# A transformer chain on eight cores: the first row stage transposes its rounded and normalised tiles by DMA instead of on TensorE

## The chip, the cores and the metric

The kernel runs as one program on the 8 NeuronCores of one Trainium2 chip. Each core computes one element of the batch: 2048 rows of 1024 values. The metric is device time in microseconds (us) of the slowest core. A profiled execution also gives the span of each core from its first to its last instruction, and a trace of the slowest one.

## The reference, cut to what matters

Two transformer layers with the normalisation ahead. The stage that this document is about computes the end of layer 0 (output projection, residual, layer norm, a linear layer on values that are rounded in blocks of 32 to a 6-bit grid, residual) and the start of layer 1 (layer norm, projection of the values).

```python
def _layernorm(x, axis=-1, eps=1e-5):
    m = jnp.mean(x, axis=axis, keepdims=True)
    v = jnp.var(x, axis=axis, keepdims=True)
    return (x - m) / jnp.sqrt(v + eps)

# layer 0
x = x + _L0_attn_ref(_layernorm(x), ...)      # ends with: einsum('bse,fe->bsf', out, Wo) + bo
x = x + _L0_ffn_ref(_layernorm(x), weight, bias)
# layer 1
x = x + _L1_attn_ref(_layernorm(x), ...)      # starts with: Q, K, V = proj(Wq), proj(Wk), proj(Wv)
x = x + _L1_ffn_ref(_layernorm(x), w_gate, w_up, w_down)

def _mx_quantize(t, eps=1e-30):               # inside _L0_ffn_ref
    blocks = t.reshape(rows, K // 32, 32)
    scales = jnp.maximum(jnp.max(jnp.abs(blocks), axis=-1) / 7.5, eps)
    q = _nearest_on_grid(blocks / scales[..., None], _GRID)      # FP6 E2M3
    return (q, scales)
# out = (xq * xs) @ (wq * ws).T + bias
```

## The kernel before, in words

The program is a row of stages, each a block of five instruction streams (SyncE, written SP, for DMA issues; GpSimd or POOL; VectorE or DVE; ScalarE or ACT; TensorE or PE). A stage starts when all streams of the one before have ended. The stages are: attention heads of layer 0, the first row stage (`rows0`), heads of layer 1, a second row stage, and the last feed-forward layer. Only `rows0` is changed.

`rows0` handles 16 tiles of 128 rows. For tile t:

- SP loads x into one of five buffers `xt` (line 1009), and POOL adds the bias of the output projection to it (`out_bias`, L1030).
- PE projects the attention output, 16 matmuls in two halves of 512 columns, into one pair of PSUM banks, `po` (`out_project`, L1156). DVE adds it to `xt` (`out_add`, L1075) and takes the statistics for the layer norm (L98, L100).
- ACT makes the reciprocal deviation in four short instructions (L1103 to L1108) and writes the normalised tile `u32` (L1117).
- DVE rounds it (`quant`, L1056 to L1069): block maxima, the scale by two short instructions (L1058, L1060), the reciprocal, a product to 8 bits, and a product back to bf16 in `xqb`.
- PE transposes `xqb` in eight 128x128 blocks into the bank `pxq` (L1181), ACT copies that to `xqT` (L1135), and PE multiplies it by the layer's weight into the bank pair `pf` (L1204).
- POOL adds the second bias to `xt` (`ffn_bias`, L1034), DVE adds `pf` (`ffn_add`, L1084) and takes the statistics of the next norm. SP stores the tile (L1021).
- ACT writes the normalised tile to `ub` (L1145). PE transposes it into the bank `pu` (L1172), ACT copies that to `u_fm` (L1129), PE projects the values into `pv` (L1192), and ACT copies them out (L1125).

The order on every engine is written out by hand, and each engine works through its list in order. In turn t of its loop DVE does `quant(t)`, `out_add(t+1)`, `ffn_add(t-1)`. PE does the first half of `out_project(t+1)`, the transposes of `ub` for tile t-2, the second half of `out_project(t+1)`, the transposes of `xqb` for tile t, the value projection for tile t-2, and the product for tile t. The last has a wait that matters here, since there is one bank pair `pf`:

```python
pe.wait_ge(fa, t)      # ahead of the product for tile t: ffn_add(t-1) has read pf
```

SP stores tile t and loads tile t+4 behind it. The kernel has transposes by DMA in other stages, with a source in DRAM: eight for the weight `c_wf` at L593 and 22 for `c_wd` at L598 and L1468, each from 1024 rows of 128 bf16 values to 128 partitions of 1024.

Of the kernel before, what the change touches and what calls it, by code (L numbers as in the profile page):

```python
# [967 lines left out]
def rows0(nc, cm, dA, dC, x_d, y_d, stg, fb_d):  # L968
# [6 lines left out]
    def sem(name):  # L975
        return nc.alloc_semaphore("r0_" + name)

    attn, u_fm, v_all, eye, ones, wo = cm.attn, cm.u_fm, cm.v_all, cm.eye, cm.ones, cm.wo[0]
    NX = 5
    sb.at += 2 * NC * D  # L980
    wf, wv = cm.wf, sb("wv", [128, NC * D], BF16)
    bob, fbb = sb("bob", [128, D], F32), sb("fbb", [128, D], F32)
    qmul, qeps = sb("qmul", [128, 32], F32), sb("qeps", [128, 32], F32)
    lsta = sb("lsta", [128, 2 * 16], F32)
# [4 lines left out]
    xqb, xqT = [sb(f"xqb{i}", [128, D], BF16) for i in range(2)], [sb(f"xqT{i}", [128, D], BF16) for i in range(2)]  # L989
    ub = [sb(f"ub{i}", [128, D], BF16) for i in range(3)]  # L990
    assert sb.at <= cm.wo_at
    po, pf, pv = ps("po", [128, 1024]), ps("pf", [128, 1024]), ps("pv", [128, 1024])
    pxq, pu = ps("pxq", [128, 1024], BF16), ps("pu", [128, 1024], BF16)

# [3 lines left out]
    om, oa, mva, rsa, ua = sem("projected"), sem("added"), sem("mean_var"), sem("rstd"), sem("u")  # L998
    q, tq, cq = Tally(nc, "r0_quant"), sem("xq_transposed"), sem("xq_copied")
    xq = sem("quantised")  # L1000
    fm, fa, mvb, rsb, ubs = sem("ffn"), sem("ffn_added"), sem("mean_var1"), sem("rstd1"), sem("u1")
    tu, cu, vm, vc = sem("u1_transposed"), sem("u1_copied"), sem("v_projected"), sem("v_copied")
    small = Tally(nc, "r0_scalar_steps")

    def sync_r0(sp):
        def load(t):
            if t >= NX:
                sp.wait_ge(st[t % NX], 16 * (t // NX))
            sp.dma_start(out=xt[t % NX][:], in_=x_d.ap()[t * 128:(t + 1) * 128, :]).then_inc(x_in[t % NX], 16)

        load(0)
        sp.dma_start(out=bob[:], in_=dA["bo_row"].ap().broadcast_to([128, D])).then_inc(bo_in, 16)
        load(1)
        sp.dma_start(out=fbb[:], in_=fb_d.ap().broadcast_to([128, D])).then_inc(fb_in, 16)
        load(2)
        load(3)
        for t in range(NT):
            sp.wait_ge(fa, t + 1)
            if t >= 1:
                sp.wait_ge(ubs, t)  # L1020
            sp.dma_start(out=y_d.ap()[t * 128:(t + 1) * 128, :], in_=xt[t % NX][:]).then_inc(st[t % NX], 16)  # L1021
            if t + 4 < NT:
                load(t + 4)
        for i in range(NX):
            sp.wait_ge(st[i], 16 * len(range(i, NT, NX)))
# [22 lines left out]
    def vector_r0(v):  # L1048
        def quant(t):
# [7 lines left out]
            v.wait_ge(q.sem, q.n)  # L1057
            v.tensor_tensor(bm[:, 32:64], bm[:, 0:32], qmul[:], ALU.mult).then_inc(q.sem, q.up())  # L1058
            v.wait_ge(q.sem, q.n)
            v.tensor_tensor(bm[:, 32:64], bm[:, 32:64], qeps[:], ALU.max).then_inc(q.sem, q.up())  # L1060
            v.wait_ge(q.sem, q.n)
# [5 lines left out]
            if t >= 2:  # L1067
                v.wait_ge(tq, t - 1)
            v.tensor_tensor(xqb[t % 2][:].rearrange("p (n i) -> p n i", i=32), q3,  # L1069
                            bm[:, 32:64].unsqueeze(2).broadcast_to([128, 32, 32]), ALU.mult).then_inc(xq, 1)  # L1070

        def out_add(t):
            v.wait_ge(xo, t + 1)
            v.wait_ge(om, t + 1)
            v.tensor_add(xt[t % NX][:], po[:], xt[t % NX][:]).then_inc(oa, 1)  # L1075
            v.wait_ge(oa, t + 1)
            if t >= 2:
                v.wait_ge(ua, t - 1)
            layer_norm_stats(v, xt[t % NX], lsta, (t % 2) * 16, cm.bn, mva)
# [7 lines left out]

        v.memset(qmul[:], 2.0 ** 6 / 7.5).then_inc(q_set, 1)
        v.memset(qeps[:], 2.0 ** 6 * 1e-30).then_inc(q_set, 1)
        v.wait_ge(q_set, 2)  # L1090
        out_add(0)
        for t in range(NT + 1):
            if t < NT:
                quant(t)
            if t + 1 < NT:
                out_add(t + 1)
            if t:
                ffn_add(t - 1)

    def scalar_r0(s):  # L1100
# [19 lines left out]
        u(0)  # L1120
        for t in range(NT + 3):
            if 3 <= t:
                k = t - 3
                s.wait_ge(vm, k + 1)
                s.activation(out=v_all[:, k * D:(k + 1) * D], in_=pv[:], func=AF.Copy).then_inc(vc, 1)  # L1125
            if 2 <= t < NT + 2:
                k = t - 2
                s.wait_ge(tu, k + 1)
                s.activation(out=u_fm[:].rearrange("p (c w) -> p c w", c=NC)[:, :, k * 128:(k + 1) * 128],  # L1129
                             in_=pu[:].rearrange("p (c w) -> p c w", c=NC), func=AF.Copy).then_inc(cu, 1)  # L1130
            if t < NT:
                s.wait_ge(tq, t + 1)
                if t >= 2:
                    s.wait_ge(fm, t - 1)
                s.activation(out=xqT[t % 2][:], in_=pxq[:], func=AF.Copy).then_inc(cq, 1)  # L1135
            if t + 1 < NT:
                u(t + 1)
            if 1 <= t <= NT:
                k, c = t - 1, (t - 1) * 16
                s.wait_ge(mvb, k + 1)  # L1140
                rstd(lstb, c, rsb)
                s.wait_ge(rsb, k + 1)
                if k >= 3:
                    s.wait_ge(tu, k - 2)
                s.activation(out=ub[k % 3][:], in_=xt[k % NX][:], func=AF.Identity, scale=lstb[:, c + 14:c + 15],  # L1145
                             bias=lstb[:, c + 15:c + 16]).then_inc(ubs, 1)

    def tensor_r0(pe):
        def out_project(t, fs):
            fsl = slice(fs * 512, (fs + 1) * 512)  # L1150
            if t == 0 and fs == 0:
                pe.wait_ge(cm.wo_in[0], 16)
            if t and fs == 0:
                pe.wait_ge(oa, t)
            for g in range(NHP):
                inst = pe.matmul(po[:, fsl], attn[:, g * T + t * 128:g * T + (t + 1) * 128],  # L1156
                                 wo[:, g * D + fs * 512:g * D + (fs + 1) * 512], start=(g == 0), stop=(g == NHP - 1))
            if fs:
                inst.then_inc(om, 1)

        out_project(0, 0)
        out_project(0, 1)
        for t in range(NT + 2):
            if t + 1 < NT:
                out_project(t + 1, 0)
            if 2 <= t:
                k = t - 2
                pe.wait_ge(ubs, k + 1)
                if k:
                    pe.wait_ge(cu, k)  # L1170
                for c in range(NC):
                    inst = pe.transpose(pu[:, c * 128:(c + 1) * 128], ub[k % 3][:, c * 128:(c + 1) * 128], eye[:])  # L1172
                inst.then_inc(tu, 1)
            if t + 1 < NT:
                out_project(t + 1, 1)
            if t < NT:
                pe.wait_ge(xq, t + 1)
                if t:
                    pe.wait_ge(cq, t)
                for c in range(NC):  # L1180
                    inst = pe.transpose(pxq[:, c * 128:(c + 1) * 128], xqb[t % 2][:, c * 128:(c + 1) * 128], eye[:])  # L1181
                inst.then_inc(tq, 1)
            if 2 <= t:
                k = t - 2
                pe.wait_ge(cu, k + 1)
                if k == 0:
                    pe.wait_ge(wv_in, 16)
                else:
                    pe.wait_ge(vc, k)
                for fs in range(2):  # L1190
                    for c in range(NC):
                        inst = pe.matmul(pv[:, fs * 512:(fs + 1) * 512], u_fm[:, c * T + k * 128:c * T + (k + 1) * 128],  # L1192
                                         wv[:, c * D + fs * 512:c * D + (fs + 1) * 512], start=(c == 0), stop=(c == NC - 1))
                inst.then_inc(vm, 1)
            if t < NT:
                pe.wait_ge(cq, t + 1)
                if t == 0:
                    pe.wait_ge(cm.wf_in, 16 * NC)
                else:
                    pe.wait_ge(fa, t)  # L1200
                for fs in range(2):
                    fsl = slice(fs * 512, (fs + 1) * 512)
                    for c in range(NC):
                        inst = pe.matmul(pf[:, fsl], xqT[t % 2][:, c * 128:(c + 1) * 128],  # L1204
                                         wf[:, c * D + fs * 512:c * D + (fs + 1) * 512], start=(c == 0), stop=(c == NC - 1))
                inst.then_inc(fm, 1)

# [615 lines left out]
```

## Time and profile before

| | us |
|---|---|
| median of 3 runs | 2192.57 |
| the three runs | 2185.66, 2192.57, 2375.39 |
| the profiled execution's own time | 2189.27 |
| its span on the slowest core (core 4) | 2187.7 |
| spans of the eight cores | 2173.4 to 2187.7 |
| PE busy in the span | 1992.4 (91%) |
| DVE busy | 1774.5 (81%) |
| ACT busy | 1492.6 (68%) |
| POOL busy | 935.7 (43%) |

The median is 3.3 us above the profiled execution. The first row stage's PE work starts at 696.1 us and the next stage's at 919.8 us of the span, so the stage takes about a tenth of the time. In the rows below, times at the start of a timeline's row are microseconds from the start of the span, and "idle before" is the time in which the engine did nothing ahead of that instruction, with what ended it.

### The profile page before, as it was taken

To read this page: it belongs to the slowest core of one execution; us is meant where nothing else is said; L and a number is where in the kernel's file an instruction comes from. 1 tells how busy PE (TensorE), PEld (TensorE's weight loads), DVE (VectorE), ACT (ScalarE), POOL (GpSimd) and SP (SyncE) were. 2 spreads that over 40 slices of the span, in tenths; PEclk is the share of its full clock that TensorE was granted. 3 is DMA by queue.
4 is the path that set the end of the run, shared out by engine and by line. 5 is a ranking of instruction groups with operands and counts; after the bars stand their busy time and mean duration, and the time that the engine had idled before them with its cause. 6 is when DMAs were issued, how large, how long until landed. Compare 5 with 4: busy or idle time off the path is not lost. (4 is left out here: it accounts for less than half of the span.)

```text
span 2187.7 us, 44321 instructions; the slowest of 8 cores (2173.4 to 2187.7 us)
## 1 busy us (share of the span) xinstructions
PE 1992.4 (91%) x13472; PEld 849.3 (39%) x13472; DVE 1774.5 (81%) x2435; ACT 1492.6 (68%) x1858; POOL 935.7 (43%) x742
## 2 busy tenths in 40 slices
PE   4999999999996799899999999998875999999998
PEld 2444444444432344433323333322432454454544
DVE  4569999998886788479888999991756999999996
ACT  4478888888895456479989999998653444444443
POOL 0076666665661343123233232321323555555553
PEclk9999999999998999999999999998987999999999
DMA  8512102220352322133335443323675010111000
GB/s 176 159 11 53 28 27 53 43 43 12 58 59 52 104 81 94 66 70 93 97 102 133 124 124 99 104 81 68 227 218 138 21 39 21 40 40 40 30 21 30
DMA packets 120611, 168.33 MB, mean 77 GB/s; under 512 B 71824, under 2 KB 75920, under 8 KB 120256
## 3 DMA queue, kind: packets, MB, share of 16 engines
q1 hardware_dynamic: 82912, 148.72, 22.6%
q0 software_dynamic: 37472, 16.78, 6.6%
q8 instruction: 118, 1.93, 0.4%
q14 instruction: 109, 0.89, 0.2%
HBM read 130.74 MB, written 43.65 MB: 80 GB/s over the span
## 5 line engine op out<-in xcount | busy, mean ns | idle before, releaser
L840 ACT ACTIVATE a_ebf<-a_psS 128x1024 bf16<-128x1024 f32 x512 | 502.7, 1029 | 30.4 <-PE a_psS L925 13.6
L935 PE MATMUL a_pA<-a_ebf,c_v_all 128*64 128x512 bf16 x1024 | 397.3, 388 | 0.3 <-ACT a_ebf L840 0.3
L936 PE MATMUL a_pA<-a_ebf,c_v_all 128*64 128x512 bf16 x1024 | 397.4, 388 | 0.0
L940 PE MATMUL a_pB<-a_ebf,c_ones 128*64 128x512 bf16 x1024 | 390.0, 381 | 4.4 <-DVE a_lsum L681 3.7
L941 PE MATMUL a_pB<-a_ebf,c_ones 128*64 128x512 bf16 x1024 | 390.2, 381 | 0.0
L713 DVE TENSOR_TENSOR a_msk<-a_psS,a_emask 128x1024 f32<-128x1024 f32 x256 | 311.2, 1216 | 76.7 <-PE a_psS L925 45.3
L881 PE MATMUL a_pj<-c_u_fm,c_wqk 128*64 128x512 bf16 x960 | 321.9, 393 | 12.3 <-DVE a_kb L694 8.1
L294 POOL TENSOR_TENSOR p_wqb<-p_q,p_scale 128x1024 bf16<-128x1024 bf16 (+1 forms) x76 | 152.8, 2027 | 421.0 <-DVE p_q L285 420.9
L924 PE MATMUL a_psS<-a_qb,a_kb 64*128 64x512 bf16 x768 | 295.8, 385 | 38.3 <-ACT a_ebf L840 22.7
L883 PE MATMUL a_pj<-c_u_fm,c_wqk 128*64 128x512 bf16 x960 | 322.3, 393 | 0.0
L837 ACT ACTIVATE a_ebf<-a_psS 128x1024 bf16<-128x1024 f32 x256 | 262.2, 1024 | 67.9 <-PE a_psS L919 66.9
L925 PE MATMUL a_psS<-a_qb,a_kb 64*128 64x512 bf16 x768 | 298.2, 388 | 0.0
L834 ACT ACTIVATE a_ebf<-a_msk 128x1024 bf16<-128x1024 f32 x256 | 268.3, 1048 | 1.1 <-DVE a_msk L713 1.0
L1636 ACT ACTIVATE f_a<-f_y 128x512 bf16<-128x512 f32 (+1 forms) x128 | 77.0, 602 | 225.1 <-POOL f_y L1492 225.1
L1492 POOL TENSOR_TENSOR f_y<-f_src,f_bm 128x512 f32<-128x512 f32 (+1 forms) x128 | 128.8, 1007 | 228.9 <-DVE f_bm L1576 224.5
L924 PEld LDWEIGHTS a_psS<-a_qb,a_kb 64*128 64x128 bf16 x768 | 70.9, 92 | 360.2 <-issue 360.2
L499 POOL TENSOR_TENSOR a_kfar<-a_kb,a_fac 64x512 bf16<-64x512 bf16 x128 | 156.4, 1222 | 92.7 <-ACT a_kb L769 81.0
L1714 PE MATMUL f_pg<-f_wgT,f_xqT 128*128 128x512 bf16 (+1 forms) x768 | 169.6, 364 | 1.5 <-ACT f_xqT L1660 0.8
L1735 PE MATMUL f_pd<-c_wd,f_hqT 128*128 128x512 bf16 x704 | 170.4, 384 | 0.0
L1720 PE MATMUL f_pu<-f_wuT,f_xqT 128*128 128x512 bf16 (+1 forms) x768 | 168.8, 363 | 0.7 <-DVE f_src L1553 0.7
L881 PEld LDWEIGHTS a_pj<-c_u_fm,c_wqk 128*64 128x64 bf16 x960 | 102.0, 109 | 164.2 <-issue 118.1
L919 PE MATMUL a_psS<-a_qfar,a_kfar 128*64 128x512 bf16 x1024 | 154.2, 380 | 1.0 <-ACT a_ebf L837 0.4
(172 smaller groups left out, 4090.4 us busy)
## 6 DMA issues: line engine op xcount, KB each, us to landing
xs<-r_xt SPq DMA_DIRECT2D x30, 512.0 KB, 3.9
r_xt<-xs SPq DMA_DIRECT2D x30, 512.0 KB, 4.3
p_wch<-f_wd SPq DMA_DIRECT2D x32, 352.0 KB, 4.1
p_wch<-f_wg SPq DMA_DIRECT2D x22, 512.0 KB, 5.3
p_wch<-f_wu SPq DMA_DIRECT2D x22, 512.0 KB, 4.3
r_xt<-x SPq DMA_DIRECT2D x16, 512.0 KB, 4.1
y<-r_xt SPq DMA_DIRECT2D x16, 512.0 KB, 2.6
a_emask<-a_gtab SPq DMA_DIRECT2D x16, 480.0 KB, 7.1
```

What stands on the lines that cost most here:

```text
L713: v.tensor_tensor(m3, p3, e3, ALU.mult).then_inc(mk, 1)
L834: s.activation(out=ebf[g % NE][:], in_=msk[(nears(g) - 1) % NM][:], func=AF.Exp).then_inc(ex, 1)
L837: s.activation(out=ebf[g % NE][:], in_=psS[g % 2][:], func=AF.Exp).then_inc(ex, 1)
L840: s.activation(out=ebf[g % NE][:], in_=psS[g % 2][:], func=AF.Exp, scale=np.float32(0.125)).then_inc(ex, 1)
L881: pe.matmul(pqk(i)[0:64, :], wqk[hp % 2][:, w0:w0 + 64], u, start=(c == 0), stop=(c == NC - 1), tile_position=(0, 0))
L883: inst = pe.matmul(pqk(i)[64:128, :], wqk[hp % 2][:, w0 + 64:w0 + 128], u, start=(c == 0), stop=(c == NC - 1), tile_position=(0, 64))
L924: pe.matmul(psS[g % 2][:, 0:512], k[0:64, ksl], q[0:64, qsl], start=True, stop=True, tile_position=(0, 0))
L925: pe.matmul(psS[g % 2][:, 512:1024], k[64:128, ksl], q[64:128, qsl], start=True, stop=True, tile_position=(64, 0)).then_inc(sc, 1)
L935: pe.matmul(pA[b % 2][0:64, :], v_all[:, vb:vb + 64], e[:, 0:512], start=first, stop=last, tile_position=(0, 0))
L936: pe.matmul(pA[b % 2][64:128, :], v_all[:, vb + 64:vb + 128], e[:, 512:1024], start=first, stop=last, tile_position=(0, 64))
L940: pe.matmul(pB[0:64, :], ones[:, 0:64], e[:, 0:512], start=first, stop=last, tile_position=(0, 0))
L941: pe.matmul(pB[64:128, :], ones[:, 0:64], e[:, 512:1024], start=first, stop=last, tile_position=(0, 64)).then_inc(pvd, 1)
```

## The change

Both transposes leave PE, and both copies of their results leave ACT. SP issues a DMA transpose from SBUF to SBUF for each: `xqb` to `xqT` (`turn_xq`), `ub` to its columns of `u_fm` (`turn_u`). The two banks that this frees (`pxq`, `pu`) become a second bank pair for the output projection, so `out_project(t)` waits for the `out_add` of two tiles before. The order gets deeper: `ffn_add` on DVE runs two tiles behind `quant` and not one, the product on PE one turn behind, the value projection four turns behind. The scale takes one DVE instruction instead of two. SP loads tile t+2 in turn t, behind both transposes (tile t+4 behind the store before), and stores tile t-2 last; five tiles are loaded ahead of the loop, four before.

```diff
-    po, pf, pv = ps("po", [128, 1024]), ps("pf", [128, 1024]), ps("pv", [128, 1024])
-    pxq, pu = ps("pxq", [128, 1024], BF16), ps("pu", [128, 1024], BF16)
+    po, pf, pv = [ps(f"po{i}", [128, 1024]) for i in range(2)], ps("pf", [128, 1024]), ps("pv", [128, 1024])
...
-        for t in range(NT):
+        load(4)
+
+        def turn_xq(t):
+            sp.wait_ge(xq, t + 1)
+            if t >= 2:
+                sp.wait_ge(fm, t - 1)
+            sp.dma_start(out=xqT[t % 2][:].rearrange("p (c i) -> p c i", c=NC),
+                         in_=xqb[t % 2][:].rearrange("p (c i) -> p c i", c=NC), transpose=True).then_inc(xq_turned[t % 2], 16)
+
+        def turn_u(t):
+            sp.wait_ge(ubs, t + 1)
+            sp.dma_start(out=u_fm[:].rearrange("p (c w) -> p c w", c=NC)[:, :, t * 128:(t + 1) * 128],
+                         in_=ub[t % NU][:].rearrange("p (c i) -> p c i", c=NC), transpose=True).then_inc(u_turned[t % NU], 16)
+
+        def store(t):
             sp.wait_ge(fa, t + 1)
-            if t >= 1:
-                sp.wait_ge(ubs, t)
             sp.dma_start(out=y_d.ap()[t * 128:(t + 1) * 128, :], in_=xt[t % NX][:]).then_inc(st[t % NX], 16)
-            if t + 4 < NT:
-                load(t + 4)
+
+        for t in range(NT + 3):
+            if t < NT:
+                turn_xq(t)
+            if 3 <= t:
+                turn_u(t - 3)
+                if t + 2 < NT:
+                    load(t + 2)
+            if 2 <= t < NT + 2:
+                store(t - 2)
...
-            v.tensor_tensor(bm[:, 32:64], bm[:, 0:32], qmul[:], ALU.mult).then_inc(q.sem, q.up())
-            v.wait_ge(q.sem, q.n)
-            v.tensor_tensor(bm[:, 32:64], bm[:, 32:64], qeps[:], ALU.max).then_inc(q.sem, q.up())
+            v.scalar_tensor_tensor(out=bm[:, 32:64], in0=bm[:, 0:32], scalar=2.0 ** 6 / 7.5, in1=qeps[:],
+                                   op0=ALU.mult, op1=ALU.max).then_inc(q.sem, q.up())
...
-        for t in range(NT + 1):
+        for t in range(NT + 2):
             if t < NT:
                 quant(t)
             if t + 1 < NT:
                 out_add(t + 1)
-            if t:
-                ffn_add(t - 1)
+            if t >= 2:
+                ffn_add(t - 2)
...
+        for t in range(NT + 4):
+            if t + 1 < NT:
+                u(t + 1)
+            if t >= 4:
+                k = t - 4
                 s.wait_ge(vm, k + 1)
                 s.activation(out=v_all[:, k * D:(k + 1) * D], in_=pv[:], func=AF.Copy).then_inc(vc, 1)
             if 2 <= t < NT + 2:
...
-            if t and fs == 0:
-                pe.wait_ge(oa, t)
+            if t >= 2 and fs == 0:
+                pe.wait_ge(oa, t - 1)
...
+        def v_project(k):
+            pe.wait_ge(u_turned[k % NU], 16 * (k // NU + 1))
...
+        def ffn_project(t):
+            pe.wait_ge(xq_turned[t % 2], 16 * (t // 2 + 1))
+            if t == 0:
+                pe.wait_ge(cm.wf_in, 16 * NC)
+            else:
+                pe.wait_ge(fa, t)
...
         out_project(0, 0)
         out_project(0, 1)
-        for t in range(NT + 2):
+        for t in range(NT + 4):
             if t + 1 < NT:
                 out_project(t + 1, 0)
...
                 out_project(t + 1, 1)
...
+            if t >= 4:
+                v_project(t - 4)
+            if 1 <= t <= NT:
+                ffn_project(t - 1)
```

## Rows read from the trace of the kernel before

**Rows 1.** Busy times by stretch: start, two inner stretches (us, engines, PE clock, DMA share)

```profile
696.00:720.00 24.00, 11.43 (x40) 4.33 (x40) 7.96 (x13) 3.40 (x6) 6.77 (x5) 0.78 0.94 200
760.00:900.00 140.00, 131.45 (x738) 63.79 (x737) 115.12 (x167) 84.99 (x152) 51.44 (x22) 0.99 0.24 85
```

**Rows 2.** Waits from 740 to 880: who waited for whom, us in total, times, longest

```profile
DVE r_xt L1075 <- PE r_po L1156: 12.3, 12, 1.1
```

**Rows 3.** Timeline of one turn: start us, us, engine line, out<-in, [idle before]

```profile
802.86 1.23 DVE L1075 TENSOR_TENSOR r_xt<-r_po,r_xt 128x1024 f32<-128x1024 f32 x1 [1.11 <-PE r_po L1156]
...
805.82 1.22 DVE L1084 TENSOR_TENSOR r_xt<-r_pf,r_xt 128x1024 f32<-128x1024 f32 x1
...
807.18 3.61 PE L1204 MATMUL r_pf<-c_wf,r_xqT 128*128 128x512 bf16 x16 [0.53 <-DVE r_xt L1084]
...
810.02 0.19 DVE L1058 TENSOR_TENSOR r_bm<-r_bm,r_qmul 128x32 f32<-128x32 f32 x1
...
810.32 0.19 DVE L1060 TENSOR_TENSOR r_bm<-r_bm,r_qeps 128x32 f32<-128x32 f32 x1
...
810.63 1.89 PE L1156 MATMUL r_po<-c_wo,c_attn 128*128 128x512 bf16 x8
...
812.36 0.61 PE L1172 MATMUL r_pu<-c_eye,r_ub 128*128 128x128 bf16 x8
...
812.81 1.89 PE L1156 MATMUL r_po<-c_wo,c_attn 128*128 128x512 bf16 x8
...
814.80 1.23 DVE L1075 TENSOR_TENSOR r_xt<-r_po,r_xt 128x1024 f32<-128x1024 f32 x1 [0.76 <-PE r_po L1156]
```

**Rows 4.** Timeline of the first turns

```profile
719.18 1.22 DVE L1075 TENSOR_TENSOR r_xt<-r_po,r_xt 128x1024 f32<-128x1024 f32 x1
...
721.45 6.18 PE L1204 MATMUL r_pf<-c_wf,r_xqT 128*128 128x512 bf16 x16 [1.38 <-ACT r_xqT L1135]
...
725.10 1.22 DVE L1056 TENSOR_REDUCE r_bm<-r_u 128x32 f32<-128x1024 f32 x1 [3.00 <-ACT r_u L1117]
...
731.18 1.22 DVE L1075 TENSOR_TENSOR r_xt<-r_po,r_xt 128x1024 f32<-128x1024 f32 x1 [1.16 <-PE r_po L1156]
```

**Rows 5.** Timeline of the end of the stage

```profile
896.10 1.22 DVE L1069 TENSOR_TENSOR r_xqb<-r_q,r_bm 128x1024 bf16<-128x1024 fp8e4 x1 [0.17 <-DVE r_q L1064]
...
906.87 1.23 DVE L1084 TENSOR_TENSOR r_xt<-r_pf,r_xt 128x1024 f32<-128x1024 f32 x1 [6.72 <-PE r_pf L1204]
...
911.11 1.24 ACT L1145 ACTIVATE r_ub<-r_xt,c_lst 128x1024 bf16<-128x1024 f32 x1
...
914.59 3.61 PE L1192 MATMUL r_pv<-r_wv,c_u_fm 128*128 128x512 bf16 x16 [1.37 <-ACT c_u_fm L1129]
...
919.77 0.38 PE L881 MATMUL a_pj<-c_u_fm,c_wqk 128*64 128x512 bf16 x1 [1.57 <-PEq L1208]
```

**Rows 6.** The DMA transposes of the other stages: issue ns min/median/max; SP's timeline

```profile
L593 SPq DMA_TRANSPOSE c_wf<-f_stg x8: 1263/2560/4957, 620.3 to 639.4; - x8
DMA to landing us min/median/max: 4.7/7.4/12.1
...
L598 SPq DMA_TRANSPOSE c_wd<-f_stg_dn x9: 1219/1321/3891, 1182.8 to 1245.6; - x9
DMA to landing us min/median/max: 3.3/5.2/8.1
...
620.26 21.70 SPq L593 DMA_TRANSPOSE c_wf<-f_stg  x8
...
1658.50 22.32 SPq L1468 DMA_TRANSPOSE c_wd<-f_stg_dn  x13
```

**Rows 7.** Loads behind a transpose (1182 to 1249): issue ns, then issue to landing

```profile
L224 SPq DMA_DIRECT2D p_wch<-f_wg x10: 383/530/532, 1184.3 to 1248.0; - x10
...
DMA to landing us min/median/max: 4.9/5.4/7.6
```

**Rows 8.** POOL's bias add, by line: count, busy, mean ns

```profile
L1030 POOL TENSOR_TENSOR r_xt<-r_xt,r_bob 128x1024 f32<-128x1024 f32 x16 | 37.7, 2354 | 8.1 <-DMA r_bob<-a_bo_row 7.2 <-DMA r_xt<-x 0.9
```

More of the change, by code:

```diff
@@ L978, in rows0 @@
     attn, u_fm, v_all, eye, ones, wo = cm.attn, cm.u_fm, cm.v_all, cm.eye, cm.ones, cm.wo[0]
-    NX = 5
+    NX, NU = 5, 3
     sb.at += 2 * NC * D
@@ L982, in rows0 @@
     bob, fbb = sb("bob", [128, D], F32), sb("fbb", [128, D], F32)
-    qmul, qeps = sb("qmul", [128, 32], F32), sb("qeps", [128, 32], F32)
+    qeps = sb("qeps", [128, 32], F32)
     lsta = sb("lsta", [128, 2 * 16], F32)
@@ L989, in rows0 @@
     xqb, xqT = [sb(f"xqb{i}", [128, D], BF16) for i in range(2)], [sb(f"xqT{i}", [128, D], BF16) for i in range(2)]
-    ub = [sb(f"ub{i}", [128, D], BF16) for i in range(3)]
+    ub = [sb(f"ub{i}", [128, D], BF16) for i in range(NU)]
     assert sb.at <= cm.wo_at
-    po, pf, pv = ps("po", [128, 1024]), ps("pf", [128, 1024]), ps("pv", [128, 1024])
-    pxq, pu = ps("pxq", [128, 1024], BF16), ps("pu", [128, 1024], BF16)
+    po, pf, pv = [ps(f"po{i}", [128, 1024]) for i in range(2)], ps("pf", [128, 1024]), ps("pv", [128, 1024])
     wv_in, bo_in, fb_in, q_set = sem("wv_in"), sem("bo_in"), sem("fb_in"), sem("quant_consts_set")
@@ L998, in rows0 @@
     om, oa, mva, rsa, ua = sem("projected"), sem("added"), sem("mean_var"), sem("rstd"), sem("u")
-    q, tq, cq = Tally(nc, "r0_quant"), sem("xq_transposed"), sem("xq_copied")
+    q = Tally(nc, "r0_quant")
+    xq_turned, u_turned = [sem(f"xq_turned{i}") for i in range(2)], [sem(f"u1_turned{i}") for i in range(NU)]
     xq = sem("quantised")
     fm, fa, mvb, rsb, ubs = sem("ffn"), sem("ffn_added"), sem("mean_var1"), sem("rstd1"), sem("u1")
-    tu, cu, vm, vc = sem("u1_transposed"), sem("u1_copied"), sem("v_projected"), sem("v_copied")
+    vm, vc = sem("v_projected"), sem("v_copied")
     small = Tally(nc, "r0_scalar_steps")
@@ L1067, in quant @@
             if t >= 2:
-                v.wait_ge(tq, t - 1)
+                v.wait_ge(xq_turned[t % 2], 16 * (t // 2))
             v.tensor_tensor(xqb[t % 2][:].rearrange("p (n i) -> p n i", i=32), q3,
@@ L1074, in out_add @@
             v.wait_ge(om, t + 1)
-            v.tensor_add(xt[t % NX][:], po[:], xt[t % NX][:]).then_inc(oa, 1)
+            v.tensor_add(xt[t % NX][:], po[t % 2][:], xt[t % NX][:]).then_inc(oa, 1)
             v.wait_ge(oa, t + 1)
@@ L1086, in ffn_add @@
             layer_norm_stats(v, xt[k % NX], lstb, k * 16, cm.bn, mvb)
-        v.memset(qmul[:], 2.0 ** 6 / 7.5).then_inc(q_set, 1)
         v.memset(qeps[:], 2.0 ** 6 * 1e-30).then_inc(q_set, 1)
-        v.wait_ge(q_set, 2)
+        v.wait_ge(q_set, 1)
         out_add(0)
-        for t in range(NT + 1):
+        for t in range(NT + 2):
             if t < NT:
@@ L1120, in scalar_r0 @@
         u(0)
-        for t in range(NT + 3):
-            if 3 <= t:
-                k = t - 3
+        for t in range(NT + 4):
[3 more added lines that the diff above has]
+                k = t - 4
                 s.wait_ge(vm, k + 1)
@@ L1126, in scalar_r0 @@
             if 2 <= t < NT + 2:
[L1127 to L1139, printed above, removed]
+                k, c = t - 2, (t - 2) * 16
                 s.wait_ge(mvb, k + 1)
@@ L1142, in scalar_r0 @@
                 s.wait_ge(rsb, k + 1)
-                if k >= 3:
-                    s.wait_ge(tu, k - 2)
-                s.activation(out=ub[k % 3][:], in_=xt[k % NX][:], func=AF.Identity, scale=lstb[:, c + 14:c + 15],
+                if k >= NU:
+                    s.wait_ge(u_turned[k % NU], 16 * (k // NU))
+                s.activation(out=ub[k % NU][:], in_=xt[k % NX][:], func=AF.Identity, scale=lstb[:, c + 14:c + 15],
                              bias=lstb[:, c + 15:c + 16]).then_inc(ubs, 1)
@@ L1152, in out_project @@
                 pe.wait_ge(cm.wo_in[0], 16)
-            if t and fs == 0:
-                pe.wait_ge(oa, t)
+            if t >= 2 and fs == 0:
+                pe.wait_ge(oa, t - 1)
             for g in range(NHP):
-                inst = pe.matmul(po[:, fsl], attn[:, g * T + t * 128:g * T + (t + 1) * 128],
+                inst = pe.matmul(po[t % 2][:, fsl], attn[:, g * T + t * 128:g * T + (t + 1) * 128],
                                  wo[:, g * D + fs * 512:g * D + (fs + 1) * 512], start=(g == 0), stop=(g == NHP - 1))
@@ L1159, in out_project @@
                 inst.then_inc(om, 1)
+        def v_project(k):
+            pe.wait_ge(u_turned[k % NU], 16 * (k // NU + 1))
+            if k == 0:
+                pe.wait_ge(wv_in, 16)
+            else:
+                pe.wait_ge(vc, k)
+            for fs in range(2):
+                for c in range(NC):
+                    inst = pe.matmul(pv[:, fs * 512:(fs + 1) * 512], u_fm[:, c * T + k * 128:c * T + (k + 1) * 128],
+                                     wv[:, c * D + fs * 512:c * D + (fs + 1) * 512], start=(c == 0), stop=(c == NC - 1))
+            inst.then_inc(vm, 1)
@@ new lines, in ffn_project @@
+        def ffn_project(t):
+            pe.wait_ge(xq_turned[t % 2], 16 * (t // 2 + 1))
+            if t == 0:
+                pe.wait_ge(cm.wf_in, 16 * NC)
+            else:
+                pe.wait_ge(fa, t)
+            for fs in range(2):
+                fsl = slice(fs * 512, (fs + 1) * 512)
+                for c in range(NC):
+                    inst = pe.matmul(pf[:, fsl], xqT[t % 2][:, c * 128:(c + 1) * 128],
+                                     wf[:, c * D + fs * 512:c * D + (fs + 1) * 512], start=(c == 0), stop=(c == NC - 1))
+            inst.then_inc(fm, 1)
@@ L1161, in tensor_r0 @@
         out_project(0, 0)
         out_project(0, 1)
-        for t in range(NT + 2):
+        for t in range(NT + 4):
             if t + 1 < NT:
                 out_project(t + 1, 0)
[L1166 to L1174, printed above, removed]
-                out_project(t + 1, 1)
[L1176 to L1206, printed above, removed]
```

## The prediction

> **What bounds the stage now.** I read the busy times by stretch first, to see whether one engine is full. In the inner 140 us of the stage PE is busy for 131.5, DVE for 115.1, ACT for 85.0, and the clock granted to PE is 0.99 [rows 1]. PE looks like the bound, so the waits come next: DVE waits for the output projection in each of 12 turns, 12.3 us in all or 1.03 a turn [rows 2], and in the timeline PE waits 0.53 for DVE's `ffn_add` in the same turn [rows 3]. Two engines that wait for each other every turn are held by a loop that runs through both. The timeline gives it [rows 3], and it closes:
>
> - `out_add` starts 802.86, `ffn_add` starts 805.82: 2.96 (the add, two statistics, the aggregate)
> - `ffn_add` itself 1.22, then 0.14 until the product starts at 807.18
> - product to the first half of the next `out_project`: 3.45 (810.63)
> - first half 1.73 (812.36), transposes of `ub` 0.45 (812.81), second half 1.89 (814.70)
> - 0.10 to the next `out_add` at 814.80
>
> The sum is 11.94, which is the turn. Only one of the two transpose groups (0.45) lies on this loop; the other stands behind `out_project`, where PE later waits anyway.
>
> **What the change does to the turn.** The decisive question is whether the loop is cut. The new `ffn_project(t-1)` still waits for `ffn_add(t-2)`, as there is one pair `pf`; `out_project(t+2)` stands behind that product in PE's list; `out_add(t+2)` needs it, and `ffn_add(t-1)` stands behind `out_add(t+2)` in DVE's list. That is the same loop once a turn, one tile older at one end. The second bank pair lifts a wait of `out_project` that was never the last one, so it is worth nothing: PE can't get past the product. What goes is the 0.45: **11.94 becomes 11.49**.
>
> The engines' own floors lie below. DVE: 11.94 less its wait 1.03, less one short instruction (810.02 to 810.32, so 0.30) [rows 3], is 10.61. PE: 11.94 less 0.53 and two transpose groups of 0.45 is 10.51. ACT loses two copies a turn and was busy 61% [rows 1], so that is worth nothing. In the new turn DVE waits 0.88 for the projection; this wait also swallows the 0.30 of the shorter scale.
>
> **The DMA queue.** A turn now moves two transposes beside one load and one store. Before, the DMA engines were 24% busy [rows 1], 2.9 us of a turn. Nothing before transposes from SBUF. The nearest rows are transposes of the same size from DRAM: 13 issued in 22.32 us, 1.72 each; 8 in 21.70, 2.71 each, with other traffic [rows 6]. With 1.72 the queue is full for 6.3 of 11.49 us, with 2.71 for 8.3. It fits, unless a source in SBUF costs over 4.3 each. I take 1.72: rows 6 have it with nothing else on the queue but two loads, and the stage's other traffic is light.
>
> Who waits for the queue? SP's list in turn t is `turn_xq(t)`, `turn_u(t-3)`, `load(t+2)`, `store(t-2)`. The transposes have room: the product of a tile comes about 16.7 us after its `quant` ended (11.49 + 0.88 + 2.96 + 1.22 + 0.14), and the value projection some 12 us after its transpose can be issued, against landings of at most 12.1 [rows 6]. The load has little. It was four tiles ahead; now it is issued only behind `quant(t)` and both transposes, and `out_add(t+2)` needs it, with POOL's bias add of 2.35 [rows 8], after 11.49 + 0.88 = 12.37 us. The chain: issues of 1.32 [rows 6] and, with one transpose ahead, about 2.0, between the median 1.32 and the greatest 3.89; the load's landing 5.4, median of loads behind a transpose [rows 7]; 2.35; five hand-overs of 0.1, as at 814.70. That is 11.6 of 12.37: **hidden, with 0.8 us to spare**. When it isn't, two turns take this chain plus DVE's 10.61, so half of each us beyond 12.37 is paid in every turn.
>
> **Start.** `out_add(1)` comes 0.30 earlier. In the next two turns DVE has no `ffn_add`; it waits for ACT instead: from 719.18 to the next `quant` at 725.10 is 5.92, and `quant` is 4.92 (to 731.18 less the wait 1.16) less 0.30 [rows 4]. 10.54 a turn for 12.0 and 11.95: 2.9 saved. Against that, PE has no value projection before turn 4. It idles some 8 us ahead of the second product, and 4.6 of each turn (11.49 less two times 3.45) around the third. Ahead of 721.45 it had worked little, and those 16 matmuls took 6.18 [rows 4] and not 3.61 [rows 3], in a stretch with a granted clock of 0.78 [rows 1]: the lower of the two levels, 1.2 GHz, for most of them. I charge 2.57 twice, +5.1; the bounds are none and three times.
>
> **Middle.** 12 turns by -0.45: -5.4. The last `quant` ends 0.30 earlier. So before the end: -0.3 - 2.9 - 5.4 - 0.3 + 5.1 = -3.8.
>
> **End.** Before, the last `quant` ends at 897.32 and the next stage's PE starts at 919.77, 22.45 later [rows 5]. In the new order there stand behind the last `quant`: `ffn_add(13)` 1.3, the product of tile 14 (ends at 5.1), the value projection of tile 12 (8.5), the product of tile 15 (12.1), `ffn_add(15)` from 12.2, `ub` 4.24 + 1.24 later (906.87 to 911.11 [rows 5]) at 17.7, its transpose by DMA, and from the value projection to the next stage 5.18 (914.59 to 919.77). For the transpose I take 4.2, between the least landing 3.3 and the median 5.2, since the queue is nearly empty [rows 6]. Together with hand-overs 27.2: +4.75. The bounds are +3.8 and, with 7.4 and a slow last projection (2.57), +10.5.
>
> **Sum.** -3.8 + 4.75 = +1.0 on the profiled execution's 2189.3, so 2190.3. The median of the runs shown is 3.3 above that execution, and another run 3.6 below it; I say **2191 us: no change**. Two per cent, 44 us, is about what a measurement of this kernel can tell from no change.
>
> **Rivals.**
> - *The load comes late* (0.28). For it: only 0.8 us of room, and the greatest landing behind a transpose is 7.6 [rows 7]. Against: landings in the inner stage would have to be worse than the median. With issues at the rate of the eight, 2.71 each, and 7.6, the chain is 15.9, the turn (15.9 + 10.61) / 2 = 13.25, 13 turns cost +23 on the forecast: 2214.
> - *A transpose from SBUF holds the queue* (0.15), the way to slower. Price by the worst rows: 4.96 held twice and a landing of 12.1 [rows 6] make the chain 24.9 and the turn 17.7, 13 turns +81: 2272. It decides from a turn of 14.8 on, a chain of 19.0, that is 4.3 us held by each. Against it: the median hold is 1.3 for nine of them and the 13 average 1.72. For it: no row has this source. The Trainium skill ("VectorE: DVE Perf Modes", The three transpose paths) speaks for this side: it gives 1309 ns for one 128x128 block by DMA and advises TensorE for such a block where PSUM will do. Eight blocks in a row would be 10.5 us, two tiles 21 a turn, and the estimate by it 16 x (21 - 11.94) = +145: 2335. The trace speaks against blocks in a row, as eight of them took 1.72 to 2.71 us [rows 6]; from SBUF no run here shows it.
> - *The best case* (0.15): PE's clock stays up in the start, the last transpose lands in 3.3. -8.9 + 3.8 = -5: 2184. For it: in the start the projection of tile 2 or 3 keeps PE at work beside the product. It can't go further, as the loop holds.
> - *Forecast* (0.42), -3 to +10 around it: 2186 to 2200.
>
> **Numbers.** Faster by over 2% would need a turn under 9 us, below both floors: 0.01. Slower by over 2% is the second rival: 0.15. The rest, 0.84, is within. The range goes from 2180 (best case, less the spread of the runs) to 2225 (a late load at its price, and a margin); it leaves out the second rival and little else.
>
> **What will show it.** Turns from `out_add` to `out_add`: 11.5 if the loop holds, 13 if the load is late (then DVE or POOL waits for a DMA of `xt`), 15 and more if transposes fill the queue (DMA share near 1). DVE's `out_add` waits 0.9 for PE. The first three products: 6.2 or 3.6. From the last `quant` to the next stage: 27. I am wrong on the loop if PE's projection runs ahead of `out_add` by more than a product, or if the turn falls to 10.6.

## The result and the profile after

The changed kernel takes 2197.4 us (median of 13 runs) against 2192.3 (13 runs beside them). The ratio is 1.0027, with a 95% interval of 1.0017 to 1.0038: **about 6 us slower**, small, but the whole interval lies above 1. The comparison leaves out disturbed runs, which is why it differs a little from the ratio of the medians. The profiled execution has a span of 2193.5 us on its slowest core, core 1 (core 4 before).

From PE's first product of the stage to PE's first of the next stage it was 223.7 us; now it is 928.36 - 697.00 = 231.4. The 7.7 more divide up as follows, from `out_add` to `out_add`:

| us | before | forecast | after |
|---|---|---|---|
| PE's first product to the first `out_add` | 11.45 | 11.45 | 10.99 |
| turn 1 | 11.64 | 11.34 | 11.36 |
| turns 2 and 3 | 23.95 | 21.1 | 20.80 |
| turns 4 and 5 | 23.89 | 28.1 | 27.84 |
| turns 6 to 15, mean of one | 11.95 | 11.49 | 12.28 |
| the last `out_add` to the end of the last `quant` | 10.83 | 10.53 | 10.55 |
| last `quant` to the next stage | 22.45 | 27.2 | 27.04 |

Every row of the forecast is within 0.5 us except the inner turns. There the loop shows once as foreseen, in turn 7, and then something adds some 0.8 us to a turn. Timeline of the changed kernel, DVE's `out_add`, two early turns: start, duration, engine and line, idle before:

```profile
779.84 1.23 DVE L1094 TENSOR_TENSOR r_xt<-r_po,r_xt 128x1024 f32<-128x1024 f32 x1 [0.96 <-PE r_po L1164]
...
791.34 1.22 DVE L1094 TENSOR_TENSOR r_xt<-r_po,r_xt 128x1024 f32<-128x1024 f32 x1 [0.41 <-PE r_po L1164]
```

11.50, with DVE waiting for PE's projection, as in [rows 3]. Two turns later (same view, with POOL and PE):

```profile
803.10 1.22 DVE L1094 TENSOR_TENSOR r_xt<-r_po,r_xt 128x1024 f32<-128x1024 f32 x1
...
807.42 3.61 PE L1190 MATMUL r_pf<-c_wf,r_xqT 128*128 128x512 bf16 x16 [1.23 <-DVE r_xt L1103]
...
809.93 2.35 POOL L1050 TENSOR_TENSOR r_xt<-r_xt,r_bob 128x1024 f32<-128x1024 f32 x1 [4.25 <-DMA r_xt<-x]
...
810.26 2.07 DVE L1078 SCALAR_TENSOR_TENSOR r_bm<-r_bm,r_qeps 128x32 f32<-128x32 f32 x1
812.44 0.35 DVE L1081 RECIPROCAL r_bm<-r_bm 128x32 f32<-128x32 f32 x1
...
815.44 1.22 DVE L1094 TENSOR_TENSOR r_xt<-r_po,r_xt 128x1024 f32<-128x1024 f32 x1
```

The turn is 12.34, and DVE's wait for PE is gone; PE waits 1.23 for DVE instead of 0.53. The one short instruction that replaced two of 0.19 [rows 3] lasts 2.07. It ends at 812.33, and POOL's bias add at 812.28. That add had waited for the load of its tile (4.25 us), which has just landed. DVE's scale in the stage, by line (count, busy, mean ns), and the same line's least, median and greatest duration:

```profile
L1078 DVE SCALAR_TENSOR_TENSOR r_bm<-r_bm,r_qeps 128x32 f32<-128x32 f32 x16 | 17.8, 1115 | 2.0 <-DVE r_bm L1076 0.5
...
L1078 DVE SCALAR_TENSOR_TENSOR r_bm<-r_bm,r_qeps x16: 192/1119/2106, 716.1 to 897.9; 128x32 f32<-128x32 f32 x16
```

In nine of the sixteen it is long, 0.75 to 2.11, and each of these nine ends 0.05 or 0.06 us after POOL's add. The profile books this wait as the instruction's own duration, so no view of waits shows it. What does is a mean of 1115 ns beside a least value of 192.

Most of these turns follow from it to 0.02 us. DVE's own work in a turn is 10.45 (measured below, in e5), and the scale here is held for 2.07 - 0.19 = 1.88: 12.33, and the turn is 12.34. Turn 8, with a scale of 1.49, would be 11.75 and is 11.76. In turn 7 the scale lasts 0.75, and that is still hidden in the wait for PE (0.41 of it is left, in the second row above). The last turn, 13.55, has a second cause on top: a product that ran largely at the lower clock, 5.30 us for 3.61 (the granted clock from 882 to 887 us is 0.66).

```profile
881.91 5.30 PE L1190 MATMUL r_pf<-c_wf,r_xqT 128*128 128x512 bf16 x16 [2.05 <-DVE r_xt L1103]
```

The DMA queue behaved better than any row before. Issue and landing of the transposes from SBUF, and of the loads from 740 to 880:

```profile
L1023 SPq DMA_TRANSPOSE r_xqT<-r_xqb x16: 1219/1229/2224, 719.5 to 901.5; - x16
...
DMA to landing us min/median/max: 2.7/2.9/7.9
...
r_xt<-x SPq DMA_DIRECT2D x10, 512.0 KB, 3.8
r_xqT<-r_xqb SPq DMA_TRANSPOSE x12, 2.9
c_u_fm<-r_ub SPq DMA_TRANSPOSE x11, 2.8
```

### The profile page after: what moved, and what is told of

Its sections match the earlier page's. It is cut to its first block and busy times, and to the rows that moved or that the text cites. A ratio compares the mean times of both kernels' runs of the same rounds, so it can differ in the third digit from the quotient of the medians.

```text
span 2193.5 us, 43698 instructions; the slowest of 8 cores (2174.7 to 2193.5 us)
## 1 busy us (share of the span) xinstructions
PE 1981.3 (90%) x13216; PEld 834.2 (38%) x13216; DVE 1785.3 (81%) x2418; ACT 1459.1 (67%) x1826; POOL 935.5 (43%) x742
## 3 DMA queue, kind: packets, MB, share of 16 engines
q1 hardware_dynamic: 116704, 157.11, 24.8%
```

## The experiments

### First set: what stretches the short instruction

There are three theories. A: a DVE instruction with two inputs in SBUF can't run beside a POOL instruction that reads SBUF. B: this one opcode can't. C: the transposes' traffic slows it.

**e1_two_ops**, the two instructions back in the changed kernel:

```diff
-            v.scalar_tensor_tensor(out=bm[:, 32:64], in0=bm[:, 0:32], scalar=2.0 ** 6 / 7.5, in1=qeps[:],
-                                   op0=ALU.mult, op1=ALU.max).then_inc(q.sem, q.up())
+            v.tensor_tensor(bm[:, 32:64], bm[:, 0:32], qmul[:], ALU.mult).then_inc(q.sem, q.up())
+            v.wait_ge(q.sem, q.n)
+            v.tensor_tensor(bm[:, 32:64], bm[:, 32:64], qeps[:], ALU.max).then_inc(q.sem, q.up())
```

> The changed kernel with the scale made by two TENSOR_TENSORs again. In the changed kernel the one SCALAR_TENSOR_TENSOR that replaced them lasts 1.9 to 2.1 us in most inner turns instead of 0.19, and ends when POOL's output-bias add ends; the turns are 12.3 and not the 11.5 of the loop. Theory B (it is this opcode that can't run beside POOL's add): both short instructions take 0.19 each, turns 11.5, the stage about 8 us shorter than in the changed kernel, ratio to the kernel before 0.998 to 1.000. Theory A (any DVE instruction with two inputs in SBUF waits for a POOL instruction that reads SBUF): the first of the two lasts as long as the one did, turns 12.3 to 12.6, ratio 1.003 to 1.005. Theory C (the transposes' traffic slows a short DVE instruction): as A, but with the ends not at POOL's ends.

Measured: ratio 1.0040 (1.0025 to 1.0056), turns 12.3 to 13.2 from turn 7 on, a little above what I gave for A. Timeline of e1, two turns:

```profile
835.78 0.19 DVE L1078 TENSOR_TENSOR r_bm<-r_bm,r_qmul 128x32 f32<-128x32 f32 x1
835.86 2.36 POOL L1050 TENSOR_TENSOR r_xt<-r_xt,r_bob 128x1024 f32<-128x1024 f32 x1 [5.19 <-DMA r_xt<-x]
836.08 2.19 DVE L1080 TENSOR_TENSOR r_bm<-r_bm,r_qeps 128x32 f32<-128x32 f32 x1
...
848.96 2.35 POOL L1050 TENSOR_TENSOR r_xt<-r_xt,r_bob 128x1024 f32<-128x1024 f32 x1 [5.01 <-DMA r_xt<-x]
849.12 0.35 DVE L1082 RECIPROCAL r_bm<-r_bm 128x32 f32<-128x32 f32 x1
849.58 2.82 DVE L1084 TENSOR_TENSOR r_q<-r_u,r_bm 128x1024 fp8e4<-128x1024 f32 x1
```

Theory B falls. Theory A's mechanism shows, though not always at the first of the two, as I had it. Whichever instruction with two SBUF inputs comes up while POOL's add runs is held to that add's end: a TENSOR_TENSOR in one turn, in the next the product to 8 bits (2.82 and not 1.23). The reciprocal, with one input, runs beside POOL in its usual 0.35.

**e2_one_input**, one instruction with one input: `v.tensor_scalar(bm[:, 32:64], bm[:, 0:32], 2.0 ** 6 / 7.5, 2.0 ** 6 * 1e-30, ALU.mult, ALU.max)`.

> The changed kernel with the scale made by one TENSOR_SCALAR (factor and floor as immediates, one input in SBUF). Theories A and B: it does not wait for POOL, lasts 0.2 to 0.3 us, turns 11.5, 8 us less than the changed kernel, ratio 0.998 to 1.000. Theory C: it is as slow as the one it replaces, ratio 1.003.

Measured: 1.0016 (1.0002 to 1.0030). Both theories' number was a miss: turns 6 to 15 sum to 122.8, as in the changed kernel. The wait went to the next instruction with two inputs. The timeline of e2 has this, and in its first two rows one case that doesn't fit theory A as I put it:

```profile
785.15 2.35 POOL L1050 TENSOR_TENSOR r_xt<-r_xt,r_bob 128x1024 f32<-128x1024 f32 x1 [4.56 <-DMA r_xt<-x]
...
786.23 1.31 DVE L1078 TENSOR_SCALAR r_bm<-r_bm 128x32 f32<-128x32 f32 x1
...
835.75 2.36 POOL L1050 TENSOR_TENSOR r_xt<-r_xt,r_bob 128x1024 f32<-128x1024 f32 x1 [5.30 <-DMA r_xt<-x]
835.77 3.42 DVE L1083 TENSOR_TENSOR r_q<-r_u,r_bm 128x1024 fp8e4<-128x1024 f32 x1
...
848.41 1.22 DVE L1083 TENSOR_TENSOR r_q<-r_u,r_bm 128x1024 fp8e4<-128x1024 f32 x1
848.62 3.22 POOL L1050 TENSOR_TENSOR r_xt<-r_xt,r_bob 128x1024 f32<-128x1024 f32 x1 [5.52 <-DMA r_xt<-x]
849.81 3.11 DVE L1088 TENSOR_TENSOR r_xqb<-r_q,r_bm 128x1024 bf16<-128x1024 fp8e4 x1 [0.17 <-DVE r_q L1083]
```

In the last of these turns (848.41) DVE came first, and POOL's add took 3.22 instead of 2.35: who comes first runs, and the other waits for its end.

The TENSOR_SCALAR has one input, and yet it took 1.31 for 0.18 and ended at 787.54, POOL's add at 787.50. In the 15 other turns it took 0.18, but in all of them it had started before POOL's add, or ran with none beside it. So the only time that it came up during the add it was held too. e2 doesn't show that one input is enough to be free of POOL; which instructions with one input are held isn't settled here.

**e3_load_first**, the same two-input instruction, but POOL's add moved off it:

```diff
+            if 3 <= t and t + 2 < NT:
+                sp.wait_ge(ubs, t - 2)
+                load(t + 2)
             if t < NT:
                 turn_xq(t)
             if 3 <= t:
                 turn_u(t - 3)
-                if t + 2 < NT:
-                    load(t + 2)
```

> The changed kernel with SP's load of tile t+2 ahead of both transposes of turn t (behind a wait for the normalised tile t-3). The SCALAR_TENSOR_TENSOR stays. POOL's output-bias add then starts some 4 to 6 us earlier in the turn, behind the other bias add. Theories A and B: no overlap is left, the instruction takes 0.19, turns 11.5, ratio 0.998 to 1.000. Theory C, or a load that is late in any case: no change on the changed kernel, 1.003.

Measured: 0.9982 (0.9972 to 0.9993), some 10 us less than the changed kernel. Timeline of e3:

```profile
823.91 1.23 DVE L1095 TENSOR_TENSOR r_xt<-r_po,r_xt 128x1024 f32<-128x1024 f32 x1 [0.61 <-PE r_po L1165]
825.75 2.36 POOL L1051 TENSOR_TENSOR r_xt<-r_xt,r_bob 128x1024 f32<-128x1024 f32 x1
...
831.08 0.19 DVE L1079 SCALAR_TENSOR_TENSOR r_bm<-r_bm,r_qeps 128x32 f32<-128x32 f32 x1
835.41 1.23 DVE L1095 TENSOR_TENSOR r_xt<-r_po,r_xt 128x1024 f32<-128x1024 f32 x1 [0.96 <-PE r_po L1165]
```

Eight turns in a row are 11.50, and all sixteen scales last 0.19. The same transposes ran beside them, so theory C falls too. What stands is **theory A, too narrow by one case**: an instruction with two SBUF inputs is held by POOL's add and holds it. It is shown by moving POOL's add with DVE's instruction unchanged, and by changing the instruction with POOL's add unmoved. Two inputs are enough for it; the TENSOR_SCALAR of e2 says that they aren't always needed.

**e4_fused_alone**, the one instruction in the kernel before.

> The kernel before with the one SCALAR_TENSOR_TENSOR alone. There POOL's two adds have ended 3 us or more before the scale is made. Theories A and B: 0.19 us, hidden in DVE's wait for PE's projection, turns 11.94, ratio 0.9995 to 1.0005. If the instruction is slow by itself: 1.007 or more.

Measured: 0.9984 (0.9969 to 1.0000), all sixteen at 0.19, inner turns 11.95. The instruction is innocent, and its 0.30 are hidden. The interval allows a small gain that neither theory has; its profiled stage was hardly shorter (223.3 us against 223.7), so I draw nothing from it.

### Second set: which part is worth what

Theory L says the inner turn is the loop over the one pair `pf`.

**e5_pf_pairs**, e3 with the second bank pair given to the product; every `pf` and `po` is changed to match:

```diff
-    po, pf, pv = [ps(f"po{i}", [128, 1024]) for i in range(2)], ps("pf", [128, 1024]), ps("pv", [128, 1024])
+    po, pf, pv = ps("po", [128, 1024]), [ps(f"pf{i}", [128, 1024]) for i in range(2)], ps("pv", [128, 1024])
...
-            if t >= 2 and fs == 0:
-                pe.wait_ge(oa, t - 1)
+            if t and fs == 0:
+                pe.wait_ge(oa, t)
...
-            else:
-                pe.wait_ge(fa, t)
+            elif t >= 2:
+                pe.wait_ge(fa, t - 1)
```

> The changed kernel with the load first and the second bank pair given to the product (pf) and not to the output projection (po). Theory L (the turn of 11.50 is the loop over the one pf: ffn_add, product, output projection, out_add): product t waits for ffn_add(t-2), the loop is cut, the turn falls to DVE's own work, 10.6 to 10.7, and the second product of the start no longer waits for the first ffn_add; 10 to 13 us less than with the load first alone, ratio to the kernel before 0.992 to 0.994. Rival M (11.50 is set by PE's or DVE's own work, or by the DMA queue): turns stay at 11.5, ratio 0.998.

Measured: 0.9904 (0.9884 to 0.9924), median 2169.6 against 2190.4: **faster than the kernel before, and so than the changed one, by about 1%**. Two `out_add` of e5:

```profile
822.14 1.22 DVE L1095 TENSOR_TENSOR r_xt<-r_po,r_xt 128x1024 f32<-128x1024 f32 x1
...
832.60 1.22 DVE L1095 TENSOR_TENSOR r_xt<-r_po,r_xt 128x1024 f32<-128x1024 f32 x1
```

The turn is 10.46, with no wait: DVE's own work. The loop is cut. Turns 4 and 5 are 10.45 as well: the second product no longer waits for the first `ffn_add`, and none of the products into `pf` is at the lower clock (3.6 us each; the granted clock from 720 to 760 is 0.94, in the changed kernel 0.67). The pair that the change gave to `po` was of no use there.

**e6_u_only**, one part alone in the kernel before: `ub` transposed by DMA, the rest as it was. Its SP list begins turn t with

```diff
+            if t:
+                turn_u(t - 1)
             sp.wait_ge(fa, t + 1)
```

and the transposes into `pu`, their copies and `pu` are gone.

> The kernel before with one part of the change alone: the normalised tile ub is transposed by SyncE's DMA, the rounded one still on PE, order and depth as before, one pair po. Theory L: the 0.45 us of these transposes leave the loop, 11.94 becomes 11.49, 15 turns give -6.8, the end is 0.9 longer, ratio 0.997 to 0.998, the same gain as the whole change with the load first. Rival: the DMA, landed some 3 us behind ub, comes later than the value projection wants it (room about 0), turns 11.7 to 11.9, ratio 0.999 to 1.000.

Measured: 0.9982 (0.9970 to 0.9994), the same ratio as the whole change with the load first. The inner turns are 11.50: one transpose group, 0.45, is all that the loop held. With one pair `po` here and two in e3 the turn is the same, so the second is worth nothing. The profiled stage as a whole shows no gain (224.1 us against 223.7): turns 2 and 3 are 12.45 and 13.90, with a product of 6.02, and the end took some back too. The last value projection of e6:

```profile
913.61 6.35 PE L1186 MATMUL r_pv<-r_wv,c_u_fm 128*128 128x512 bf16 x16 [5.60 <-DMA c_u_fm<-r_ub]
```

6.35 instead of 3.61 [rows 5], after 5.6 us without work: the lower clock.

**e7_pairs_not_deep** and **e8_not_deep**: `ffn_add(t-1)` in turn t as before the change, the value projection three turns behind, SP's turn is `turn_xq(t)`, `store(t-1)`, `load(t+3)`, `turn_u(t-1)`; e7 has two pairs `pf`, e8 two pairs `po`.

```diff
-            if t >= 4:
-                v_project(t - 4)
-            if 1 <= t <= NT:
-                ffn_project(t - 1)
+            if t >= 3:
+                v_project(t - 3)
+            if t < NT:
+                ffn_project(t)
```

> Both transposes by DMA, bank pairs for the product, and ffn_add one tile behind as in the kernel before (value projection three turns behind); the load of tile t+3 behind the store of tile t-1, so POOL's adds end before quant starts. Theory L: turns of 10.6 to 10.8, no cold products in the start, from the last quant to the next stage 21 and not 27: ratio 0.990 to 0.993. Rival: with the product of tile t waiting for its transpose (3.1 us behind quant) PE's list is too full, turns 11.0 to 11.5, ratio 0.994 to 0.997.

> As the last, but with the bank pairs left to the output projection as in the change: it tells what the deeper order costs. Theory: turns 11.5 by the loop, the start as in the kernel before (no products at the lower clock in turns 3 and 4), the end 21 to 22 us: ratio 0.996 to 0.997, against 0.998 of the deep order with the load first. Rival: the depth is what hides the DMA's 3 us; without it turns of 12 and more, ratio 1.000 or above.

Measured: e7 0.9934 (0.9913 to 0.9955), e8 0.9994 (0.9982 to 1.0007). The inner turns are as expected, mostly 10.45 and 11.50, and so is the end of e8, 21.9. The start is not: turn 2 takes 15.9 and 17.1 us, and there are products at the lower clock where I had expected none (turn 4 of e7 is 13.1, turns 3 and 4 of e8 are 13.9 and 13.8). Nor is the end of e7, 24.8 for 21. The products of e7 that waited for their transpose:

```profile
723.26 6.12 PE L1190 MATMUL r_pf<-c_wf,r_xqT 128*128 128x512 bf16 x16 [10.49 <-DMA r_xqT<-r_xqb]
729.22 3.62 PE L1164 MATMUL r_po<-c_wo,c_attn 128*128 128x512 bf16 x16
...
746.73 6.33 PE L1190 MATMUL r_pf<-c_wf,r_xqT 128*128 128x512 bf16 x16 [6.99 <-DMA r_xqT<-r_xqb]
...
886.40 6.47 PE L1190 MATMUL r_pf<-c_wf,r_xqT 128*128 128x512 bf16 x16 [3.36 <-DMA r_xqT<-r_xqb]
```

While the stage's weights and first tiles are still being loaded [rows 1, DMA share 0.94], the first transpose is slow to land (7.9 in the changed kernel, the greatest of 16). In this order `out_project(2)` stands behind the product that waits for it. The depth pays for itself there: it hides the slow first transposes, and with pairs of `pf` it costs nothing in the start. The last row is the product of the last tile, 2.9 us longer than at full clock, and about what the end of e7 has more than that of e8. My expectations had left out the wait for the transpose in the start, in both, and the lower clock behind such waits.

**e9_pairs_short_end**, e5 with the product ahead of the value projection and `ub` ahead of the copy in the last five turns.

> As e5_pf_pairs, but in the last five turns PE does the product ahead of the value projection and ACT writes ub ahead of copying the values out. In e5 the last products stand behind value projections that nothing waits for, and it takes 26.9 us from the last quant to the next stage. Theory (the deeper order's end is a chain product, ffn_add, ub, transpose, value projection, in which two value projections stand needlessly): 21 to 22 us, ratio 0.987 to 0.989 against 0.990. Rival: the gaps that this opens on PE make it run at its lower clock in the end, and a value projection of 6.3 instead of 3.6 eats half: 24 to 25 us, ratio 0.989 to 0.990.

Measured: 0.9902 (0.9888 to 0.9917), no better than e5, and the end is 28.3 us. Neither theory explains it. `ffn_add(15)` does come earlier (8.8 us behind the last `quant` and not 11.9), and one product falls to the lower clock (5.30 us). But four value projections now stand in a row, and with one pair `pv` each waits for the copy of the last. Timeline of e9:

```profile
889.30 3.61 PE L1182 MATMUL r_pv<-r_wv,c_u_fm 128*128 128x512 bf16 x16 [1.26 <-ACT c_v_all L1159]
894.18 3.61 PE L1182 MATMUL r_pv<-r_wv,c_u_fm 128*128 128x512 bf16 x16 [1.26 <-ACT c_v_all L1159]
899.06 3.61 PE L1182 MATMUL r_pv<-r_wv,c_u_fm 128*128 128x512 bf16 x16 [1.26 <-ACT c_v_all L1159]
```

4.88 each. What I had called needless had been filling gaps.

**e10_pairs_two_ops**, e5 with the two short instructions.

> As e5_pf_pairs, but with the scale made by two TENSOR_TENSORs again. In e5 DVE has no wait for PE, so its own work is the turn: theory: turns 10.75 where e5 has 10.45, 16 times 0.30 = 4.8 us, ratio 0.992 to 0.993. Rival (PE's floor of 10.5 is as near, so DVE's instruction is hidden): turns 10.5 to 10.6, ratio 0.990 to 0.991.

Measured: 0.9927 (0.9909 to 0.9944), turns 10.75. The same 0.30 that is hidden in the kernel before is paid in full once DVE is the bound. The turns show it; the two intervals, this and that of e5, overlap.

## Why the prediction was wrong

I forecast +1 us, no change. It is +6, and clear of the noise, so a direction was there that I did not call. By the steps:

- **The loop** (11.94 becomes 11.49): right. 11.50 in e3, e6 and e8, and e5 cuts it as the argument says. So is the worth of nothing for the second pair `po`, and 10.61 as DVE's floor (10.45 to 10.81 in e5).
- **The start**: right. Turns 2 and 3 at 10.19 and 10.61 for 10.54 each; two products at the lower clock, 6.12 (turn 4) and 5.94 (turn 5), cost 3.95 against 11.95 a turn (5.1 - 0.9 = 4.2 forecast).
- **The end**: 27.04 for 27.2, and part of that is luck. From `ub` written to the value projection it was 3.1 (920.03 to 923.17), not 4.2. But `ub` started 5.50 behind `ffn_add(15)`, not 4.24, as ACT first copied out a value projection that PE had only just finished. I had left that out, and the two errors cancel.
- **The queue**: right in size, on the safe side. A transpose from SBUF is issued in 1.23 and lands in 2.9; the rival with 4.3 us or more held is refuted. The Trainium skill's 1309 ns for a 128x128 block by DMA ("VectorE: DVE Perf Modes", The three transpose paths) would make, as an estimate, 10.5 us of eight in a row; here eight take 2.9 together, so blocks don't follow one another at that price.
- **The load, where it failed**: the step "hidden, with 0.8 us to spare", which put its cost at nothing. I asked only whether `out_add(t+2)` would have its tile in time. It had: the add ended at 812.28, 9.1 us behind the end of `quant` where I had 11.6, and `out_add` started at 815.44. I did not ask what DVE does while POOL's add runs at its new place. Before the change that add followed the other bias add, beside DVE's statistics and `ffn_add`; behind both transposes it falls into `quant`, whose instructions read two inputs from SBUF. My own numbers put it there: an add from 9.2 to 11.6 behind the end of one `quant` meets the next, which ends at 11.5. Turns 6 to 15 sum to 122.8, where e3 has 115.7: 7.1 us, of which the product at the lower clock in turn 15 took 1.2. With the load moved ahead, and nothing else changed, the kernel is at 0.9982.
- With it failed the term for the shorter scale: priced at -0.30, hidden, from rows in which POOL stands still. It was, in nine turns, the instruction that waited.

The rival "the load comes late" had the right place and the wrong mechanism: it priced a wait of `out_add` for a DMA. None came in the inner turns. The sign that I gave for it did: POOL waited for the load in each of ten turns, 42.2 us in all. POOL had that time, so the sign did not tell the rival from what happened.

The profile before held the warning, in a stage that I had looked at for the same opcode. DVE's scale in the heads of layer 1, where POOL multiplies beside it (kernel before: ns min/median/max):

```profile
L265 DVE SCALAR_TENSOR_TENSOR p_scale<-p_bm,p_floor x76: 188/212/3425, 937.8 to 1470.2; 128x64 f32<-128x64 f32 x44, 128x44 f32<-128x44 f32 x32
```

The greatest value is 18 times the least, for nearly the same amount of work, and no view of waits names a cause. Nearly all of the long ones end within 0.3 us of the end of a POOL multiply. The Trainium skill states the rule ("SBUF — State Buffer", Who interferes with whom): a VectorE instruction with two SBUF inputs and a GpSimd instruction that reads SBUF exclude each other, and the second to issue blocks fully. e1 and e2 agree in both directions: 2.19 for 0.19, and POOL's 3.22 for 2.35.

What stays open: e4's small gain, and how often the start falls to the lower clock. e4, whose PE has the same work as the kernel before, had one turn of 14.40 in its profile where that kernel had 11.95; one profile each can't tell how often. The profile of the kernel before may have been a lucky one: in all eleven comparisons the profiled stage is 2 to 6 us longer, against its 223.7, than the ratio of the runs says (the changed kernel 7.7 against 5.9, e6 +0.4 against -3.9). Open as well is which instructions with one input POOL holds, as it held the TENSOR_SCALAR of e2.

## What to carry to other kernels

When a transfer is moved, follow what it feeds to its new place in time, and ask what the engines beside it do there; "early enough for its reader" is half the question. Look at the least and the greatest duration of instructions with a fixed size: the waits of VectorE and GpSimd for each other stood in no list of waits here. And before a buffer is doubled, write down the loop that closes the turn: the same two banks were worth nothing on the output projection and 0.8% on the product.

## What the runs showed of the hardware

- A DMA transpose of 128x1024 bf16 from SBUF to SBUF: 1.23 us of SP's time, 2.8 to 2.9 us to landing in the inner turns beside a load and a store per turn, up to 7.9 while the stage's weights load.
- VectorE and GpSimd, each with two inputs in SBUF, shut each other out: 2.07 for 0.19 on one side, 3.22 for 2.35 on the other. The reciprocal (0.35), the block maxima (1.22) and `out_add` with its other input in PSUM (1.22) ran beside GpSimd at full speed. The TENSOR_SCALAR with one SBUF input did not, the one time that it came up during GpSimd's add (1.31 for 0.18).
- Behind stretches without work PE ran products of 16 matmuls in 5.9 to 6.5 us and not 3.6: 6.12 behind 7.37 us and 5.94 behind 4.44 in the changed kernel, where the granted clock from 720 to 760 us was 0.67 on average, and 6.47 behind 3.36 in e7. The gap just before doesn't decide alone: behind 3.99 us a product took 3.61 in the kernel before and 6.06 in e4.
